# Gated layer of a two-layer decoder: biases by one selector product, input rows joined on POOL

**Trace summary.** The page is one execution under the profiler, slowest core; times in us unless marked ns, Lnnn a source line. Parts: engine busy times, 40 slices in busy tenths (PEclk is TensorE's granted clock), DMA queues, the critical chain, the costliest instruction groups (busy, mean ns, idle before and its releaser), DMA issues. The chain is left out here.

```text
span 5321.7 us, 64601 instructions
## 1 busy us (share of the span) xinstructions
PE 4279.8 (80%) x19937; PEld 2594.0 (49%) x19937; DVE 3086.4 (58%) x7266; ACT 2153.1 (40%) x4699; POOL 2229.8 (42%) x1929
## 2 busy tenths in 40 slices
PE   5878778787877659999998678878787787867998
PEld 2444434444444348888887344444443444433443
DVE  6465564756647336666665355455554555546775
ACT  2332414334143225555554345354452544523332
POOL 1433324343233446666665234143341524422443
PEclk8989999999999879999999899999899998988999
DMA  2000000000000048778786312122131221302110
GB/s 80 9 28 17 26 19 17 27 8 27 25 18 27 9 130 231 226 232 233 227 230 172 109 33 70 55 49 72 28 79 53 51 65 29 85 21 107 64 52 18
DMA packets 247644, 406.99 MB, mean 76 GB/s; under 512 B 49754, under 2 KB 115482, under 8 KB 247426
## 3 DMA queue, kind: packets, MB, share of 16 engines
q1 hardware_dynamic: 209538, 332.95, 20.3%
q0 software_dynamic: 37888, 71.49, 5.9%
HBM read 255.13 MB, written 82.07 MB: 63 GB/s over the span
## 5 line engine op out<-in xcount | busy, mean ns | idle before, releaser
L1529 POOL TENSOR_TENSOR l_probs<-l_probs,l_rsum 128x1024 f32<-128x1024 f32 x256 | 484.0, 1893 | 368.1 <-DVE l_rsum L1482 365.9
L919 PE MATMUL moe_bank<-moe_rowsT_part,moe_gu_part 128*128 128x256 f32 x4608 | 571.8, 285 | 11.6 <-DVE moe_rowsT_part L1028 7.5
L919 PEld LDWEIGHTS moe_bank<-moe_rowsT_part,moe_gu_part 128*128 128x128 f32 x4608 | 562.6, 193 | 28.5 <-issue 27.0
L381 PE MATMUL l_bank<-l_kpad,l_qT 128*128 128x128 f32 (+3 forms) x1024 | 329.2, 451 | 142.2 <-PEq L742 142.2
L472 POOL TENSOR_TENSOR l_probs<-l_probs,l_rsum 128x256 f32<-128x256 f32 (+3 forms) x256 | 318.4, 1253 | 294.6 <-DVE l_rsum L427 294.6
L1475 DVE TENSOR_REDUCE l_nmax<-l_psum 128x2 f32<-128x1024 f32 x256 | 313.1, 1223 | 179.4 <-PE l_psum L1435 176.9
L1504 ACT ACTIVATE l_probs<-l_psum,l_nmax 128x512 f32<-128x512 f32 x512 | 347.4, 685 | 165.3 <-DVE l_nmax L1475 162.9
L447 ACT ACTIVATE l_probs<-l_probs,l_nmax 128x384 f32<-128x384 f32 (+3 forms) x512 | 282.9, 554 | 296.2 <-DVE l_nmax L420 296.2
L420 DVE CUSTOM_DVE_ANT_0 l_probs<-l_bank,l_bias 128x384 f32<-128x384 f32 (+3 forms) x512 | 230.7, 488 | 220.1 <-PE l_bank L381 220.0
L1464 PE MATMUL l_psum<-cst_ident,l_probs 128*128 128x128 f32 x2048 | 296.9, 282 | 49.7 <-ACT l_pT L1514 41.6
L919 PE MATMUL moe_bank<-moe_dn_part,moe_hid_part 128*128 128x512 f32 x1152 | 281.0, 397 | 66.6 <-POOL moe_hid_part L1106 58.6
(11 more groups left out here) (264 smaller groups left out, 8663.0 us busy)
## 6 DMA issues: line engine op xcount, KB each, us to landing
moe_w_gu<-in_w_gate SPq DMA_DIRECT2D x64, 768.0 KB, 9.9
moe_w_gu<-in_w_up SPq DMA_DIRECT2D x64, 768.0 KB, 12.1
moe_w_dn<-in_w_down SPq DMA_DIRECT2D x64, 768.0 KB, 6.5
l_q_stack<-l_q_high SPq DMA_DIRECT2D x256, 64.0 KB, 2.0
l_k_stack<-l_k_high SPq DMA_DIRECT2D x256, 64.0 KB, 2.0
l_k_stack<-l_k_low SPq DMA_DIRECT2D x256, 64.0 KB, 2.0
l_q_stack<-l_q_low SPq DMA_DIRECT2D x256, 64.0 KB, 2.0
scratch_rows<-l_x2w SPq DMA_DIRECT2D x8, 1152.0 KB, 4.9
```

The costliest lines, as they stand in the source:

```text
L381: mm = pe.matmul(bank[2 * (n % 2) + hh][:, 0:width(t)], qT[:, g, t * P:(t + 1) * P], kpad[:, HG * g + 2 * p + hh, 0:width(t)], start=True, ...
L919: mm = pe.matmul(out, left(a).bitcast(F32R), right(b).bitcast(F32R), start=(first and k == 0), stop=(last and k == len(TERMS) - 1))
L1529: pool.tensor_tensor(pr, pr, rsum[:, n % DEEP, :].rearrange("p (h a) -> p h a", a=1) .to_broadcast([P, 2, S]), ALU.mult).then_inc(probs_re ...
```

**Old kernel.**

| what | before |
|---|---|
| median of 3 runs, us | 5323.14 (5321.99 to 5323.77) |
| profiled execution, us | 5323.47 |
| its span in the trace, us | 5321.7 |
| busy PE / DVE / ACT / POOL, us | 4279.8 / 3086.4 / 2153.1 / 2229.8 |
| mean granted TensorE clock | 0.935 |
| first and last bias product of the gated layer start, us | 4817.5 and 5308.7 |

**Computes.**

```python
def _gated_bottleneck(x2d, conv_w, conv_b, gamma, beta, lin_w, lin_b):
    xc = jnp.einsum('ngf,gf->ng', x2d.reshape(n, g, 4), conv_w) + conv_b
    ...            # batch norm over all rows, then gelu
    return xa @ lin_w.T + lin_b
score_out = softmax(_gated_bottleneck(x2d, so_...))
s_v_out, s_i_out = jax.lax.top_k(score_out, 32)
full = jnp.einsum('blc,co->blo', x, weight)
out_branch = scatter_add(take_along_axis(full, s_i_out) * s_v_out)
score_in = softmax(_gated_bottleneck(x2d, si_...))
s_v_in, s_i_in = jax.lax.top_k(score_in, 32)
x_sparse = scatter_add(take_along_axis(x, s_i_in) * s_v_in)
in_branch = jnp.einsum('blc,co->blo', x_sparse, weight)
...
x = _layernorm(x + out_branch + in_branch + bias)
```

**Modification.** The three bias rows (two of the linear layers, one of the output) are each split into three parts that fp32r holds exactly, on partitions 0, 32 and 64 of `b_rows`; `picks` holds ones in these three rows. A single fp32r product of the two gives the bias. The parts are made on DVE before the batch norm's scale. The product that added x in `total` is gone; POOL adds x to `zo` in a second pass instead.

```diff
-  pe.matmul(bank[units(t)[br]], row0[:, :], b_lin[:, br, :], start=True, stop=False)
+  pe.matmul(bank[units(t)[br]], picks[:, :].bitcast(F32R), b_rows[:, br, :].bitcast(F32R),
+            start=True, stop=False)
...
   def total(t):
-      pe.matmul(bank[7], row0[:, :], b_out[:, :], start=True, stop=False)
-      pe.matmul(bank[7], ident[:, :], x[:, (t // NT) % RINGX, t % NT, :], start=False, stop=False)
+      pe.matmul(bank[7], picks[:, :].bitcast(F32R), b_rows[:, 2, :].bitcast(F32R), start=True, stop=False)
       pe.wait_ge(zo_done, t + 1)
...
   @block.vector
-  dve.memset(row0[:, :], 0.0).then_inc(row0_done, 1)
-  dve.wait_ge(row0_done, 1)
-  dve.memset(row0[0:1, :], 1.0).then_inc(row0_done, 1)
+  dve.tensor_scalar(picks[:, :].bitcast(F32R), zeros[:, :], 0.0, None, ALU.mult).then_inc(picks_done, 1)
+  dve.wait_ge(picks_done, 1)
+  for i in range(3):
+      at = slice(i * DH, i * DH + 1)
+      dve.tensor_copy(picks[at, :].bitcast(F32R), whole[at, :]).then_inc(picks_done, 1)
...
   dve.wait_ge(setup_in, 16 * 7)
+  dve.tensor_scalar(b_rows[:, :, :].bitcast(F32R), b_all[:, :, :], 0.0, None, ALU.mult).then_inc(rows_done, 1)
+  rest, steps_done = b_all, 1
+  for i in range(3):
+      dve.wait_ge(rows_done, steps_done)
+      at = slice(i * DH, i * DH + 1)
+      dve.tensor_copy(b_rows[at, :, :].bitcast(F32R), rest[at, :, :]).then_inc(rows_done, 1)
+      steps_done += 1
+      if i < 2:
+          dve.tensor_copy(b_part[:, :, :].bitcast(F32R), rest[:, :, :]).then_inc(rows_done, 1)
+          dve.wait_ge(rows_done, steps_done + 1)
+          dve.tensor_tensor(b_rest[:, :, :], rest[:, :, :], b_part[:, :, :], ALU.subtract).then_inc(rows_done, 1)
+          rest, steps_done = b_rest, steps_done + 2
   link(dve.tensor_tensor(bscale[:, :], brstd[:, :], gamma[:, :], ALU.mult))
...
   def weigh(t):
...
-      pool.tensor_tensor(zo[:, t % 2, :], expv[:, u, :], fulls[:, t % 2, :], ALU.mult).then_inc(zo_done, 1)
+      pool.tensor_tensor(zo[:, t % 2, :], expv[:, u, :], fulls[:, t % 2, :], ALU.mult).then_inc(zo_part, 1)
+      pool.wait_ge(zo_part, t + 1)
+      pool.tensor_tensor(zo[:, t % 2, :], zo[:, t % 2, :], x[:, (t // NT) % RINGX, t % NT, :], ALU.add)\
+          .then_inc(zo_done, 1)
```

More of the change, by code:

```diff
@@ L1861, in gated_layer_stage @@
         w_lin = sb("w_lin", [P, 2, D])
-        b_lin = sb("b_lin", [P, 2, D])
-        b_out = sb("b_out", [P, D])
         gamma = sb("gamma", [P, 2])
         beta = sb("beta", [P, 2])
-        row0 = sb("row0", [P, P])
+        picks = sb("picks", [P, P])
+        b_all = sb("b_all", [P, 3, D])
+        b_rest = sb("b_rest", [P, 3, D])
+        b_part = sb("b_part", [P, 3, D])
+        b_rows = sb("b_rows", [P, 3, D])
         conv = sb("conv", [P, 2, B, S])
@@ L1895, in gated_layer_stage @@
         nmean = sb("nmean", [P, 2])
-        setup_in, row0_done, bn_step, bn_var, bn_rstd, bn_ready, gelu_done = (
-            sem(n) for n in ("setup_in", "row0_done", "bn_step", "bn_var", "bn_rstd", "bn_ready", "gelu_done"))
+        setup_in, picks_done, rows_done, bn_step, bn_var, bn_rstd, bn_ready, gelu_done = (
+            sem(n) for n in ("setup_in", "picks_done", "rows_done", "bn_step", "bn_var", "bn_rstd", "bn_ready", "gelu_done"))
         conv_in = [sem(f"conv_in{b}") for b in range(B)]
@@ L1907, in gated_layer_stage @@
         full_full, fulls_done = sem("full_full"), sem("fulls_done")
-        zo_done, xs_done = sem("zo_done"), sem("xs_done")
+        zo_part, zo_done, xs_done = sem("zo_part"), sem("zo_done"), sem("xs_done")
         xsT_full, xsT_out = sem("xsT_full"), sem("xsT_out")
@@ L1922, in load @@
                     if b >= RINGX:
-                        sp.wait_ge(in_full, NT * (b - RINGX + 1))
+                        sp.wait_ge(zo_done, NT * (b - RINGX + 1))
                         sp.wait_ge(xs_done, NT * (b - RINGX + 1))
@@ L1935, in _ @@
                 for br in range(2):
-                    sp.dma_start(b_lin[:, br, :], A["b_lin"][br:br + 1, :].to_broadcast([P, D])).then_inc(setup_in, 16)
-                sp.dma_start(b_out[:, :], A["b_ffn1"].rearrange("(a n) -> a n", a=1).to_broadcast([P, D]))\
+                    sp.dma_start(b_all[:, br, :], A["b_lin"][br:br + 1, :].to_broadcast([P, D])).then_inc(setup_in, 16)
+                sp.dma_start(b_all[:, 2, :], A["b_ffn1"].rearrange("(a n) -> a n", a=1).to_broadcast([P, D]))\
                     .then_inc(setup_in, 16)
@@ L1996, in _ @@
                 pe.wait_ge(setup_in, 16 * 7)
-                pe.wait_ge(row0_done, 2)
+                pe.wait_ge(picks_done, 4)
+                pe.wait_ge(rows_done, 8)
                 for t in range(2):
@@ L2071, in _ @@
                 link = chain_of(dve, bn_step)
-                dve.memset(row0[:, :], 0.0).then_inc(row0_done, 1)
-                dve.wait_ge(row0_done, 1)
-                dve.memset(row0[0:1, :], 1.0).then_inc(row0_done, 1)
+                zeros, whole = cst["upper"], cst["ones"]
+                dve.tensor_scalar(picks[:, :].bitcast(F32R), zeros[:, :], 0.0, None, ALU.mult).then_inc(picks_done, 1)
[3 more added lines that the diff above has]
+                    dve.tensor_copy(picks[at, :].bitcast(F32R), whole[at, :]).then_inc(picks_done, 1)
                 for b in range(B):
```

**After the run.** New time over old: 1.0122, so slower.

| what | before | after |
|---|---|---|
| median, us | 5323.23 (4 runs) | 5388.9 (4 runs, 5382.8 to 5391.74) |
| profiled execution, us | 5323.47 | 5388.77 |
| its span, us | 5321.7 | 5387.0 |
| mean granted TensorE clock | 0.935 | 0.919 |

The ratio is 1.0122 with a 95% interval of 1.0105 to 1.0140: slower by 66 us, where 25 us had been forecast.

The account below looks back on a forecast made before the run. It took the loop through PE's total, DVE's statistics, POOL's chain and the next transposes to bound the last stage: 5323 + 11 (preparation) - 3 - 2 (shorter tiles) + 19 (clock) = 5348 us, range 5325 to 5368.

Parts of the forecast that it names:

- The loop that sets the period: Last stage: total on PE, statistics and maxima on DVE, POOL's chain, next transposing product, next total; tiles every 14.98 us.
- the two beside it: Last stage, bias products of the two linear layers: cheaper ones were to lengthen only PE's idle time.
- start 0.1 us earlier: Total in the last stage: with x joined by POOL, `zo` used at 5023.6 instead of 5023.68; 3 us in all.
- The preparation: DVE, between weights' arrival and batch-norm scale: one zeroing, five copies, two subtractions of 1,536 columns; estimated to add 11 us.
- That the clock would fall, and behind which gaps: PE, last stage: gaps of about 2.2 us before transposes and 1.3 us before the total; clock from 1.00 to 0.50.
- Without the clock's fall the sum: Whole kernel at full TensorE clock: forecast time 5329 us.
- the gain on the loop: Last stage, tile period: 0.1 us saved a tile, 3 us in all; the last two, not overlapped, may give 2 us.
- the clock's fall: TensorE in the last stage: some three us at half clock under the total's products; 0.6 us a tile, 19 us in all.
- the limit of 1.7 us: Total in the last stage: a fall of some three us under its five remaining products costs up to 1.7 us a tile.
- The landing: Last stage: where the clock's slow stretch lands relative to the total's products; cost up to 1.7 us, estimated 0.6 us a tile.

**Why the prediction was right in direction and wrong in size.**

The main cause of the 66 us is TensorE's granted clock, which in the kernel after falls to 0.50 once in each of 28 successive tiles of the gated layer, for 167 us in all, under the products that set the period. Three extra products a tile, which only fill PE's two idle gaps, keep the clock at 1.00 and bring the kernel from 5388.9 to 5329.57 us, 1.0006 (0.9997 to 1.0016) of the kernel before. Apart from the place of one wait nothing else was changed there, and POOL's second pass stayed.

What held:

- The loop that sets the period (end of a tile's total, statistics and maxima on DVE, POOL's chain, the next transposes, the next total) was read rightly. PE was not the bound although it was 93% busy, so taking products from it could not shorten the stage by what they had cost. With only the bias products made cheaper and the clock full, a tile took 14.35 us, 0.63 us less: what the one bias product on the loop saved, and nothing for the two beside it.
- The `zo` product was to start 0.1 us earlier after the join on POOL. It starts 2.53 us after the transposes instead of 2.68 us. With the join on POOL alone the tiles lie 14.93 us apart instead of 14.98 us, half of the 0.1 us that had been summed, and the kernel takes 5320.22 us, 0.9994 (0.9984 to 1.0003) of before: no difference that can be told from zero.
- The preparation was put at 11 us and stands in the way with 9.4 us; 2.7 us of it come back while PE fills its first tiles. That this came so close is in part luck: scaled by columns, the two operations it was worked out from (0.48 us for a 512-column copy, 2.16 us for a 1,536-column subtraction) add up to 13 us. A 1,536-column copy took 0.95 us and not 1.44, the subtraction 1.76 us.
- That the clock would fall, and behind which gaps, was forecast: 2.2 us before the transposes and 1.3 us before the `zo` product. Where the clock was full, 2.23 and 1.16 us were measured.
- Without the clock's fall the sum was 5329 us. With the gaps filled the kernel took 5329.57 us; that it came so close is in part luck, too: the preparation, less what came back, was put 4 us too high, and the gain on the loop 1.5 us too high.

What failed is one term of the sum: the clock's fall was put at 0.6 us a tile, 19 us in all, from one stretch of some three us that lands under the critical products only in part, with 1.7 us as the most that a tile could lose. The runs showed stretches of about 6.8 us in three tiles of four (21 of 28) and 3.4 us in the fourth. From the start of the `zo` product to the statistics that wait for the total there were 7.45 us in a tile with a long stretch, against 4.56 us in the kernel before. Tiles with a long stretch took 17.3 to 18.0 us and those with a short one 15.5, against 14.98 before: the short ones cost about the 0.6 us of the estimate, the long ones 2.3 to 3.0 us. The 31 tiles from the first to the last statistics cost 57.6 us, 1.86 us each, three times the estimate. For a stretch of 3.4 us the limit of 1.7 us was right: in two variants with such stretches alone, a tile with one took 16.03 us instead of 14.35, and 16.63 instead of 14.93. Both lengths stood in the attention stage of the kernel before: 0.50 from about 4724.6 to 4728.0 us, and again from about 4731.4 to 4738.2 us. Only the first was priced.

The landing was wrong, too: it was averaged, as if it were left to chance. In the kernel after, the falls keep step with the tiles, and each long stretch covers the `zo` product and most of the products behind it. Which gaps there are decides how many tiles are hit. With only the second gap (1.13 us, the first cut to 0.56 us) the clock fell in 6 of 28 tiles, and the kernel took 5338.95 us; with only the first (2.2 us, x joined by PE) it fell in 12 of 28, and the kernel took 5331.34 us, the shorter total being given back by the falls; in both, each of these stretches lasted about 3.4 us. With both gaps, about 1.4 us of work between them at full clock, it fell in all 28, and mostly for twice as long. What makes a stretch last 6.8 instead of 3.4 us was not tried by itself and stays open.

The Trainium skill's page "TensorE: Matmul & The Clock Gate", section "HAM oscillation — how this bites in real kernels", describes a matrix kernel whose clock falls again in every tile because PE waits for DMA between its bursts of products. The trace after agrees in that the clock falls in every tile (28 falls in 28 tiles); it differs in the wait, which is for POOL's chain here, and no more than 2.24 us at a time, shorter than the waits of the page.

**What to carry to other kernels.**

Before taking work from an engine that looks full, find the loop that sets the period; where TensorE waits for another engine, cheaper products beside that loop turn into idle time. If that idle time is followed by products on the loop, let the range reach to half the clock for all of them in every tile, and do not count on an average fall; how many tiles are hit depends on the gaps (here none, 6, 12 or all of 28). To test it, put throwaway products into the gaps: if the kernel gets faster with more work, and the granted clock stays full, it was the clock.

**What the runs showed of the hardware.**

The clock fell without any long pause: the longest idle time of PE in these 28 tiles of the kernel after was 2.24 us, in one variant 1.14 us. With gaps of 0.98 and 0.54 us it did not fall from 4865 to 5275 us. In the kernel after, the falls keep step with the tiles, three long stretches and one short, again and again. And the same POOL work with 1.71 us plus 0.86 us of useless products a tile on PE (at the 0.86 us between the starts of fp32 products) ran 59 us faster than without them.
